# Latent attention of a two-layer kernel: q and k projected once per batch element, head parts in row tiles

**Trace summary.** How to read it: one execution, slowest core, us unless ns; L and a number is a source line. 1 busy time by engine, 2 the same in 40 slices (tenths; PEclk the granted TensorE clock), 3 DMA queues, 4 the chain that set the end, 5 groups by cost and what they waited for, 6 DMA issues and landing times. The chain is left out here.

```text
span 3360.8 us, 49995 instructions
## 1 busy us (share of the span) xinstructions
PE 2798.8 (83%) x12723; PEld 1633.7 (49%) x12724; DVE 2713.2 (81%) x3412; ACT 2008.9 (60%) x4017; POOL 1739.2 (52%) x1497
## 2 busy tenths in 40 slices
PE   4688888888888888888888588756999999998998
PEld 3344445444454544444444366532444444444984
DVE  5899999999999999999999355676777777775556
ACT  2588888888888888888887434322444444443321
POOL 2455555555555555555555200643666666663076
PEclk9899999999999999999998799967999999999999
DMA  6000000000000000000000041330000000001552
GB/s 242 18 25 24 24 25 25 24 24 23 24 23 24 24 24 24 24 23 23 23 23 21 9 120 48 82 96 6 12 11 11 11 11 11 11 11 45 156 163 69
DMA packets 180401, 135.84 MB, mean 40 GB/s; under 512 B 22264, under 2 KB 164458, under 8 KB 178922
## 3 DMA queue, kind: packets, MB, share of 16 engines
q1 hardware_dynamic: 168042, 109.85, 10.4%
q0 software_dynamic: 12288, 25.19, 2.7%
HBM read 67.85 MB, written 50.33 MB: 35 GB/s over the span
## 5 line engine op out<-in xcount | busy, mean ns | idle before, releaser
L1146 DVE COPY_PREDICATED cw_table_ps<-cw_masks,cw_table_ps 128x1024 f32<-128x1024 int16 (+5 forms) x384 | 540.7, 1408 | 51.2 <-DVE cw_table_ps L1146 1.7
L1346 PE MATMUL cw_scores_ps<-cw_kT,cw_qT 128*128 128x512 f32 x1024 | 554.0, 669 | 25.8 <-ACT cw_kT L1213 18.1
L1834 ACT ACTIVATE la_probsT<-la_turned_ps 128x512 f32<-128x512 f32 x512 | 292.0, 596 | 405.8 <-PE la_turned_ps L1903 405.7
L1365 PE MATMUL cw_turn_ps<-ident,cw_probs 128*128 128x128 f32 x2048 | 317.1, 305 | 181.0 <-ACT cw_probs L1273 113.6
L1227 ACT COPY cw_logits<-cw_scores_ps 128x1024 f32<-128x1024 f32 x256 | 258.9, 1012 | 294.0 <-PE cw_scores_ps L1346 294.0
L1779 DVE TENSOR_REDUCE la_neg_max<-la_scores_ps 128x1 f32<-128x512 f32 x512 | 329.9, 676 | 107.7 <-PE la_scores_ps L1890 103.7
L1365 PEld LDWEIGHTS cw_turn_ps<-ident,cw_probs 128*128 128x128 f32 x2048 | 253.1, 155 | 322.2 <-issue 161.9
L1053 POOL CAST cw_shift_f<-cw_shift 128x1280 bf16<-128x1280 int16 x64 | 80.0, 1250 | 588.9 <-DVE cw_masks L1130 588.9
L1273 ACT ACTIVATE cw_probs<-cw_logits,cw_neg_max 128x512 f32<-128x512 f32 x512 | 364.1, 727 | 12.4 <-DVE cw_neg_max L1153 9.2
L1346 PEld LDWEIGHTS cw_scores_ps<-cw_kT,cw_qT 128*128 128x128 f32 x1024 | 200.1, 216 | 189.8 <-issue 153.8
L1153 DVE TENSOR_REDUCE cw_neg_max<-cw_logits 128x4 f32<-128x2048 f32 x128 | 290.4, 2269 | 0.0
(11 more groups left out here) (254 smaller groups left out, 5850.0 us busy)
## 6 DMA issues: line engine op xcount, KB each, us to landing
cw_x_batch<-xn_T SPq DMA_DIRECT2D x64, 256.0 KB, 2.4
expert_x<-attn_out SPq DMA_DIRECT2D x6, 2048.0 KB, 28.4
ex_x_in<-expert_x SPq DMA_DIRECT2D x48, 256.0 KB, 3.1
expert_y<-ex_y_out SPq DMA_DIRECT2D x48, 256.0 KB, 2.2
cw_wout<-Wout_dram SPq DMA_DIRECT2D x256, 32.0 KB
expert_x<-attn_out SPq DMA_DIRECT2D x5, 1024.0 KB, 10.4
be_x_tile<-expert_x SPq DMA_DIRECT2D x80, 64.0 KB, 1.9
expert_y<-be_y_out SPq DMA_DIRECT2D x80, 64.0 KB
```

What stands on the lines that cost most here:

```text
L1146: dve.copy_predicated(rows[:, :, far + 1:H1][:, :, ::-1], masks[:, i, :, far + 1:H1][:, :, ::-1], rows[:, :, 1:H1 - far][:, :, ::-1]).then ...
L1346: op = pe.matmul(scores_ps[:, h, :], qT[:, k, b * P:(b + 1) * P], kT[:, h], start=True, stop=True)
L1365: op = pe.transpose(turn_ps[:, c % 2, b * P:(b + 1) * P], probs[:, h, b, c], core.ident[:])
L1834: act.activation(probsT[:, u % 2, c, :], turned_ps[:, c % 2, :], ACT.Exp).then_inc(exp_done, 1)
```

**Old kernel.**

| | before |
|---|---|
| median of three runs | 3362.72 us |
| the profiled execution's own time | 3362.49 us |
| its span, first to last instruction | 3360.8 us |
| mean granted TensorE clock | 0.923 |
| PE busy | 2798.8 us (83%) |
| DVE busy | 2713.2 us (81%) |
| ACT busy | 2008.9 us (60%) |
| POOL busy | 1739.2 us (52%) |

**Computes.**

```python
q = (x @ Wq + bq).reshape(B, S, H, Dh)
latent = x @ Wl + bl
k = (latent @ Wk + bk).reshape(B, S, H, Dh)
v = (latent @ Wv + bv).reshape(B, S, H, Dh)
scores = jnp.einsum('bihd,bjhd->bhij', q, k) * SCALE
attn = jax.nn.softmax(scores, axis=-1)
out = jnp.einsum('bhij,bjhd->bihd', attn, v).reshape(B, S, D)
out = out @ Wo + bo
```

**Patch.** The norm phase projects q and k of all heads once per batch element, splits them on ScalarE and GpSimd, and stores the parts in DRAM. ScalarE and TensorE do part of this before the ranking's work and the rest behind it. In the attention phase the DMA queue of SP loads the parts of each group, so that each head has a row tile of its own: 32 rows, four of them for the maxima, four left empty, 24 for the products of parts. Scores run on 32 rows in place of 96 or 128. The values of two units are weighed together every second step, each head and key-block parity into a column tile of 32. Output is accumulated over the groups of a batch element, with its bias, and added to x once. The loop body is now a batch element, not a pair of groups.

```diff
 # norm phase, ScalarE and TensorE
+                if latent is not None:
+                    latent_act(act, range(0, 2))
                 rank_act(act)
                 if latent is not None:
-                    latent_act(act)
+                    latent_act(act, range(2, G + 1))
...
-                    latent_pe(pe)
+                    latent_pe(pe, range(0, G // 2))
                 rank_pe(pe)
+                if latent is not None:
+                    latent_pe(pe, range(G // 2, G + 1))
+                owner_pe(pe)
 # norm phase, SP, behind the loads of the expert weights
+    def store_parts(sp):
+        for g in range(G):
+            s = g % 2
+            for full, split, hi, lo, rows in ((q_out, q_split, q_hi, q_lo, la.q_rows), (k_out, k_split, k_hi, k_lo, la.k_rows)):
+                sp.wait_ge(full, 2 * g + 2)
+                sp.dma_start(rows[g, 0], hi[:, s, :].bitcast(F32)).then_inc(written[s], 16)
+                sp.wait_ge(split, g + 1)
+                sp.dma_start(rows[g, 1], lo[:, s, :].bitcast(F32)).then_inc(written[s], 16)
...
 # norm phase, GpSimd, last
+        def split(g):
+            s = g % 2
+            pool.wait_ge(q_out, 2 * g + 2)
+            if g >= 2:
+                pool.wait_ge(written[s], 64 * (g // 2))
+            pool.tensor_tensor(q_lo[:, s, :], q_full[:], q_hi[:, s, :], ALU.subtract).then_inc(q_split, 1)
+            pool.wait_ge(k_out, 2 * g + 2)
+            pool.tensor_tensor(k_lo[:, s, :], k_full[:], k_hi[:, s, :], ALU.subtract).then_inc(k_split, 1)
 # norm phase, TensorE
         def project(g):
+            pe.matmul(flat(turned[:, 1]), wq[:], tokens(g), start=True, stop=True).then_inc(q_done, 1)
...
+        def from_latent(g):
+            pe.matmul(score_ps[:, 1, :], wk[:], lat[:, g % 2, :], start=True, stop=True).then_inc(k_done, 1)
...
 # norm phase, ScalarE (keep_values does the same for k_hi and k_full)
+        def keep_q(g):
+            s = g % 2
+            act.wait_ge(q_done, g + 1)
+            if g >= 2:
+                act.wait_ge(written[s], 64 * (g // 2))
+            act.activation(q_hi[:, s, :], flat(turned[:, 1]), ACT.Identity, bias=bq_col[:], scale=scale).then_inc(q_out, 1)
+            if g >= 1:
+                act.wait_ge(q_split, g)
+            act.activation(q_full[:], flat(turned[:, 1]), ACT.Identity, bias=bq_col[:], scale=scale).then_inc(q_out, 1)
...
 # attention phase: loads
+            @block.sync
+            def _(sp):
+                for it in range(ITS):
+                    if it >= 2:
+                        sp.wait_ge(turned, TB * HG * (it - 1) + 1)
+                    for u in range(HG):
+                        sp.dma_start(q_words[at:at + 2 * DH, r, :], q_hi.unsqueeze(0).to_broadcast([2, DH, S])
+                                     ).then_inc(parts_loaded[r], 16)
+                        sp.dma_start(q_words[at + 2 * DH:at + 3 * DH, r, :], q_lo).then_inc(parts_loaded[r], 16)
+                        sp.dma_start(k_words[at:at + 2 * DH, r, :], la.k_rows[b, :, head]).then_inc(parts_loaded[r], 16)
+                        sp.dma_start(k_words[at + 2 * DH:at + 3 * DH, r, :], k_hi).then_inc(parts_loaded[r], 16)
...
 # GpSimd
-                def low_part(it, r):
-                def own_q(m, u, it, r):
-                    pool.tensor_scalar(qh[0:L3, u, :], q_parts[:, r, :], own[0:L3, u:u + 1], None,
-                                       ALU.mult).then_inc(qh_ready, 1)
...
 # VectorE
-                def group_weights(it):
-                def low_k(it, r):
...
+                    dve.tensor_tensor(q_parts[32 * u:32 * u + TB, r, :].rearrange("p (b q) -> p b q", b=TB),
                                       max_ps[0:TB, 0:P].unsqueeze(1).to_broadcast([TB, TB, P]), la.own_block[:],
                                       ALU.mult).then_inc(max_rows, 1)
...
+                    between = (lambda i: invert(it - 1, i)) if u == 3 and group(it - 1) else None
+                    if g == 1 and u == 2 and group(it - 2):
+                        add_output(b - 1)
 # ScalarE: keep_projections is gone
 # TensorE
-                def project(it):
+        def tile(u):
+            return slice(32 * u, 32 * u + 32)
...
-                    pe.matmul(scores_ps[:, b % 2, :], qh[0:L3, u, b * P:(b + 1) * P], k_parts[0:L3, r, :],
+                    pe.matmul(scores_ps[:, c % 2, :], q_parts[tile(u), r, c * P:(c + 1) * P], k_parts[tile(u), r, :],
-                    pe.matmul(turned_ps[:, c % 2, :], k_parts[:, r, c * P:(c + 1) * P], qh[:, u, :],
+                    pe.matmul(turned_ps[:, c % 2, :], k_parts[tile(u), r, c * P:(c + 1) * P], q_parts[tile(u), r, :],
...
+                def weigh(m, it, u, half):
+                    pe.wait_ge(exp_done, TB * (m + 1) + 2 * half + 3)
+                    for head in (u, u + 1):
+                        for i in range(2):
+                            c, at = 2 * half + i, 32 * (2 * (head % 2) + i)
+                            pe.matmul(out_ps[at:at + 32, :], vh[:, head, c, :], probsT[:, head, c, :],
+                                      start=(u == 0 and half == 0), stop=(u == 2 and half == 1)).then_inc(weighed, 1)
...
                     for c in range(TB):
+                        if exists(n):
+                            scores_by_keys(n, g, u, c)
+                        if exists(n + 2):
+                            scores(n + 2, *ahead, c)
+                        if u % 2 == 0 and c % 2 == 1 and exists(n - 2):
+                            weigh(n - 2, *last, c // 2)
                         if c == 0 and exists(n + 1):
                             turn_maxima(n + 1, (u + 1) % HG)
+                    if u == 2 and group(it - 1):
                         sums(it - 1)
+                    if u == 1 and group(it - 2):
+                        output(*((b, g - 2) if g >= 2 else (b - 1, g + 2)))
```

More of the change, by code:

```diff
@@ L1434 @@
     HG = 4
+    PARTS = 8
+    MAX_ROWS = 4
     def __init__(self, nc, ctx, d):
@@ L1480, in on_sync @@
+    bq_scaled = sem("bq_scaled")
+    q_done, l_done, k_done, v_done = sem("q_done"), sem("l_done"), sem("k_done"), sem("v_done")
+    q_out, l_out, k_out, v_out = sem("q_out"), sem("l_out"), sem("k_out"), sem("v_out")
+    q_split, k_split = sem("q_split"), sem("k_split")
+    written = sem("written0"), sem("written1")
     def on_sync(sp):
         start_at_one(sp, la.counted.values(), ())
-        for dst, src in ((wl[:], Wl), (bias[:], bl)):
+        for dst, src in ((wl[:], Wl), (bias[:], bl), (wq[:], Wq)):
@@ L1483, in on_sync @@
             sp.dma_start(dst, src).then_inc(loaded, 16)
-        sp.dma_start(bo_all[:], bo.to_broadcast([P, P])).then_inc(bo_loaded, 16)
+        for g in range(HG):
+            sp.dma_start(bq_col[g * F:(g + 1) * F], bq[0:F, g:g + 1], allow_slow_non_contiguous=True).then_inc(loaded, 16)
+        sp.dma_start(la.bo_row[:], bo.unsqueeze(1).to_broadcast([1, TB, P])).then_inc(wo_loaded, 16)
         sp.wait_ge(zeroed, 3)
         sp.dma_start(wv[0:L + 1, :], Wv).then_inc(loaded, 16)
-        sp.dma_start(la.wk[0:Wk.shape[0], :], Wk).then_inc(attention_loaded, 16)
@@ L1488, in on_sync @@
[L1488 to L1492, removed]
+        sp.dma_start(wk[0:L + 1, :], Wk).then_inc(loaded, 16)
+        by_head = Wo.rearrange("(g u e) c -> u e g c", u=HG, e=DH)
+        for u in range(HG):
+            for i in range(2):
+                at = 32 * (2 * (u % 2) + i) + 16 * (u // 2)
+                sp.dma_start(la.wo[at:at + DH], by_head[u]).then_inc(wo_loaded, 16)
@@ new lines, in store_parts @@
+    def store_parts(sp):
[6 more added lines that the diff above has]
+                sp.dma_start(rows[g, 1], lo[:, s, :].bitcast(F32)).then_inc(written[s], 16)
+        sp.wait_ge(wo_loaded, (2 * HG + 1) * 16)
+        for s in range(2):
+            sp.wait_ge(written[s], 64 * (G // 2))
@@ L1511, in on_pool @@
[L1511 to L1519, removed]
@@ L1520, in on_pool @@
-        pool.wait_ge(set_up, 7)
-        pool.affine_select(out=la.own_v[:], in_=la.own_v[:], compare_op=ALU.is_ge, fill=0.0, base=DH - 1,
-                           pattern=[[DH, HG], [-1, F]], channel_multiplier=0).then_inc(set_up, 1)
+        pool.memset(la.max_row[:], 1.0).then_inc(set_up, 1)
+        pool.wait_ge(values_set, 1)
+        for u in range(HG):
+            at = 16 * (u // 2) + DH
+            pool.memset(la.vh[:, u, :, at:at + DH], 1.0).then_inc(values_set, 1)
+        pool.wait_ge(set_up, 3)
@@ L1530, in on_pool @@
[L1530 to L1538, removed]
@@ new lines, in on_pool @@
+        pool.wait_ge(set_up, 5)
+        pool.affine_select(out=la.max_row[:], in_=la.max_row[:], compare_op=ALU.is_ge, fill=0.0, base=la.MAX_ROWS - 1,
+                           pattern=[[32, HG]], channel_multiplier=-1).then_inc(set_up, 1)
+        pool.wait_ge(set_up, 6)
+        for u in range(1, HG):
+            pool.tensor_tensor(la.ones_row[:], la.max_row[:, 0:1] if u == 1 else la.ones_row[:], la.max_row[:, u:u + 1],
+                               ALU.add).then_inc(set_up, 1)
```

(185 more changed lines are left out.)

239 lines of the change are left out of this document (85 added, 154 removed).

**Predicted.** TensorE set the attention stage's group time before; VectorE was to set it after, at 21.1 us a group. 3363 - 90 (32 groups) + 12 (preparation) + 25 (clock) = 3310 us, range 3265 to 3365.

**Effect.** The kernel now needs 3.7% more time.

The changed kernel takes 3488.84 us (median of four runs) against 3363.39 us: ratio 1.0366, interval 1.0353 to 1.0379. It is 125 us slower.

What follows compares the result with a forecast made beforehand.

Steps and rivals of the forecast that it cites:

- The forecast's slower case: Attention stage: clock falls to about 0.8, 80 us come back, 20 us more preparation and drains; 3375 us; chance of slower 0.15.
- drains between tile shapes: TensorE switching tile shapes: with more preparation, 20 us more, counted only in the way to a slower kernel.
- the term for the clock: Attention stage: a less busy TensorE is granted less clock; a partial drop may return some 25 us.
- A second term: VectorE's wait for scores in the attention stage: not in the sum, so 0 us per group.
- VectorE's work: Attention stage, per group: reductions 10.3, reciprocals 3.6, maxima 2.7, output addition 0.2; 16.8 us.
- its waits for the turn: VectorE idle for turned maxima, per group: three of four 0.92 us waits open (2.8), plus 1.5 for work queued ahead.
- VectorE sets the pace: Attention stage: with TensorE relieved, VectorE bounds a group at 21.1 us, 2.8 less than before, 90 us over 32 groups.
- Column tiles: Weighing on TensorE: four tiles side by side should need about 1 us per unit's eight passes, in place of 1.94.
- Preparation: Stage before attention: project q and k for eight batch elements, split, store and reload; 12 us on the path.
- The order: Attention stage: weighing, sums and output queued ahead of the turn of the maxima add about 1.5 us a group.

**Why the prediction was wrong.**

The change was forecast at 3310 us (3265 to 3365), mostly faster; it took 3488.8 us, where the kernel before took 3363.4.

**The main cause is TensorE's clock.** In the attention stage (2600 to 2800 us) the kernel before was granted 0.96 of the full clock, the changed kernel 0.56. With the scores contracted over all 128 rows again, and nothing else of the change undone but where q's rows are zeroed and kept, the clock was 0.89 and the kernel took 3359.5 us: 129 us back, against a loss of 125. So it is the 32-row tiles for the scores that took the clock from 0.89 to 0.56. That edit gives up the overlap of two scores (0.74 us for both in place of 0.50 at the same clock, below), so without the clock it would have been expected to cost. Matmuls that nobody reads, added to the changed kernel with its row tiles kept, raised the clock to 0.80 and also made it faster, by 35 us.

The forecast's slower case also named drains between tile shapes as a cost; that was an estimate, and no run shows the term. In the traces row tiles add no such cost: take the changed kernel with its weighing in column halves, once with 32-row scores and once with 128 rows, where both were granted a clock of 1.00 (2714 to 2718 us and 2715 to 2718 us). With 32 rows a weighing block starts 0.33 us after the score ahead of it, and the next scores start 1.87 us after the block starts (2714.09, 2714.42, 2716.29 us); with 128 rows it is 0.33 and 1.88 us (2715.97, 2716.30, 2718.18 us).

**The step that failed** is the term for the clock: "a partial drop may return some 25 us". The 25 us was the author's estimate; the earlier trace rows give only 0.64 with TensorE busy 52% and 0.96 with 95%. It was put as if the clock followed TensorE's busy share alone. It did not: in the changed kernel TensorE was busy 91% at 0.56, and with only half of the weighing moved to another place in the order 95% at 0.50, where the kernel before had 95% at 0.96. The forecast's way to a slower kernel named the clock, but at 0.8 and 3375 us. What the term measured was 129 us, and that against 0.89, not against the full clock.

**A second term was put at nothing.** The sum has no wait of VectorE for scores, and gives no reason, though VectorE stood idle 29.8 us of 200 for them in the kernel before. With 128 rows again it was 18.0 us of 200: 2.1 us a group, about 66 us over 32 groups. Without its clock term the forecast is 3285 us; the 74 us from there to the 3359.5 us measured with the clock back are mostly this wait, and 9 us of preparation.

**What was sized well.** VectorE, per group of four units, from its groups and windows, 2600 to 2800 us (reductions over sixteen give the groups). "128 rows" is the changed kernel with the scores over all 128 rows again, "128 rows, weighing spread" the same with half of the weighing also moved away from the turn of the maxima:

| us per group | forecast | after | 128 rows | 128 rows, weighing spread |
|---|---|---|---|---|
| busy | 16.8 | 16.1 | 16.3 | 16.3 |
| idle for the turned maxima | 4.3 | 8.6 | 4.5 | 2.4 |
| idle for scores | 0 | 2.7 | 2.1 | 2.0 |
| group | 21.1 | 27.4 | 22.9 | 20.6 |

VectorE's work came out as forecast, and its waits for the turn did once the clock was back. That VectorE sets the pace is not shown: busy time and waits add up to the group whichever engine does, and with 128 rows VectorE was busy 142.75 of 200 us and TensorE 172.27. At a granted clock of 0.50 (the kernel after, 2722.7 to 2727 us) the long blocks ahead of the turn take about twice as long, 2.08 us for the sums in place of 1.12 at 1.00 (128 rows, 2717.87 us), and the wait for the turn about doubled, from 4.5 to 8.6 us a group. Part of the wait for scores with 128 rows comes from blocks that run at a clock of 0.50 just after the reciprocals (1.94 us at 2703.61 us).

**Column tiles.** Four were forecast at about 1 us a block of eight passes; 1.06 us was measured at a granted clock of 1.00, 1.94 at 0.50 (with 128 rows, 2714.75 and 2703.61 us). With 128 rows for the scores, going back to column halves cost 114 us. Tiles ran side by side here: two scores in different row tiles started in the same hundredth of a microsecond (2711.53 us), and four column tiles nearly halved the block at a clock of 1.00, from the 1.94 us of two halves (2716.30 us, with 128 rows) to 1.06. A side-by-side pair of scores took 0.50 us at a clock of 1.00 (2713.75 to 2714.25 us, in the run with 32-row scores and column halves). But in the changed kernel it took 0.79 us at 0.50, and the two one after another over 128 rows at 1.00 took 0.74 us (2709.81 to 2710.55): the clock took back what the row tiles gave.

**Preparation** of q and k in the stage before was put at 12 us and cost 21, read off the first scores (2305.6 us before, 2326.9 after): 5 us by which the ranking gets to its end later (2295.9 and 2301.2), 11 us in which its last step waits for a small matmul behind the projections, and 5 us more from that step to the first scores. The forecast has the ranking end near 2294 us; in the trace before its last step ends at 2296.6. This is read from the traces, not from an experiment.

**The order** (weighing, sums and output queued ahead of the turn) was in the sum with 1.5 us a group. Moving half of the weighing away from the turn gave 42 us alone and 79 us on top of the 128 rows: 3280.9 us, 2.5% faster than before the change. So the rest of the change, with that order, gave some 82 us where 53 were forecast; the row tiles undid it first, and with the clock back the order still held 79 of them.

What stays open: by what the clock is granted; whether it is the height of the row tiles or the overlap of two of them that lowers it, since the edit to 128 rows takes away both; and whether tiles of a height between 32 and 128 rows would have kept it. None of this was tried.

**What to carry to other kernels.**

A smaller tile was not free time on TensorE here: read the granted clock of the stage, not the busy share alone, after each retiling, since two scores ran side by side and a weighing block took 1.93 us at a clock of 0.50 in place of 1.06 at 1.00. Where smaller tiles lower the clock, as they did here from 0.89 to 0.56 in the stage, contracting over all rows with zeros can be the faster choice: it gave 129 us. And keep long blocks out of the queue ahead of the small matmul that another engine waits for: moving half of them gave 42 to 79 us.

**What had not been expected of the hardware.**

- With 32-row scores and weighing in 32-column tiles TensorE stayed at 0.55 to 0.57 of its clock from 2400 to 3200 us while it was busy 88 to 92%, and at 0.50 from 2400 to 3000 us with half of the weighing moved in the order (busy 95%). The same two kernels with scores over 128 rows were granted 0.87 to 0.94 between 2400 and 3000 us.
- Column tiles of 32 columns cost no clock that shows where the scores have 128 rows: 0.89 with them, 0.91 with halves of 64 (2600 to 2800 us). With 32-row scores, halves of 64 had 0.71 in place of 0.56 in the same stretch.
- Six added matmuls a group, each of 128 rows and 64 columns, took the clock from 0.56 to 0.80 (0.71 between 2400 and 2600 us) and 35 us off the time.
- At the same granted clock, 1.00, going into and out of 32-row tiles cost nothing that the timeline shows: 0.33 us from a score to the weighing block behind it, with 32 rows as with 128.
